# Order of three instruction groups in the two-layer attention and FFN kernel: intra-tile products, one reciprocal, one top-k step

## The chip, the cores and the metric

The kernel runs on one core of a Trainium2 chip. The metric is the device time of one execution in microseconds. A core has TensorE (PE, with its weight loads shown as PEld), VectorE (DVE), ScalarE (ACT), GpSimd (POOL) and the SyncE queue for transfers. Each engine works through its own list of instructions in order, and the lists meet only at semaphores.

## The reference, cut to what matters

The input u has 2 sequences of 1024 tokens, 256 wide. Layer 0 adds a gated linear recurrence and a sparse FFN; layer 1 adds a causal linear attention with 16 heads and a gated FFN with table weights (688 wide).

```python
# layer 0, FFN: keep the 102 largest of 1024 hidden values of each token
z = xn @ ternary(W_syn).T + b_syn
thresh = top_k(z, 102)[0][:, -1:]
hidden = where(z >= thresh, relu(z), 0)
out = layernorm(xn + hidden @ ternary(W_out).T + b_out)
# layer 1, attention, per head (es = exp(s), enz = 1 / cumsum(es))
A  = where(mask, q @ k.T * scale, 0)
ok = enz * (A @ es)
W2 = where(mask, (softmax(ok) * enz) @ es.T, 0)
o  = W2 @ v                       # then rms norm, gate, Wo
# layer 1, FFN
h = silu(x @ gate.T) * (x @ up.T);  y = h @ down.T
```

## The kernel before

After a prologue (both recurrences, weights, tables) the kernel walks over 16 tiles of 128 tokens. Each tile has four groups g = 0 to 3 of four heads. The past of a sequence is held in running sums: `s_qk` (sum of k times es), `csum` (sum of es) and `s_v` (sum of es times v). Within a tile the causal products are 128 x 128.

Each engine has a function `step(i, g)` with its list for tile i and group g, written out by hand; `tiles` runs it in a loop. Three stages overlap in one step: the current group (`now`), the group before it (`prv`), and the one before that (`prv2`); the projections are those of the next group (`nxt`). A wait names the semaphore (`unit(engine, semaphore, i, g)`).

**PE in one step.** Transposes of q and k; the sum for `csum`; transposes of the softmax weights and of es; in g = 0 the down product of the FFN of the tile before. Then in g = 0 the gate product and in g = 3 the up product (`ffn`, 36 matmuls). Then the intra-tile product A of the current group into bank 4 (`p_a`), in g = 3 the transpose `l0_xT`, the product W2 of the group before (`p_w2`). `scores()` multiplies the masked A with es and k with es (`p_ok`, `p_su`); it stands right after W2 in g = 0 and 3, and after the q and k projections in g = 1 and 2. Then come the output transposes (L744), the product with v, the Wo product, the s product, the sum for `s_v` (`p_s2`), and the projections of gate and v. Step g = 1 ends with three pieces of layer 0 for later tiles: `l0_hT` (L511), which waits for the thresholded hidden values (`z_hid`), `l0_z` and `l0_out`.

**DVE in one step.** The mask of A (L1347, `v_a`), the mask of W2 (L1351, `v_w2`), in g = 0 the three products of the FFN with its tanh (L1358), in g = 3 the three products with up (L1343, ahead of the masks), the reciprocal of the denominators (L1364, `v_enz`), the two halves of the rotary product (L1307, L1308), the sum into `s_qk` (L1378), the score scaling (L1381, L1383), the sum into `s_v` (L1398), a clip (L1403), a small reciprocal (L1406), the gate (L1416). Between them stand the 25 steps of the top-k of a later tile, each a MAX8 (L1030) or a MATCH_REPLACE8 (L1027), dealt out by `TOP_OF` over g = 2, 3, 0, 1; the calls `some(n)` issue the next n of the group's share. The last share ends in g = 1, where `l0_hidden` (L1036, L1038) thresholds the hidden values and sets `z_hid`.

ACT evicts and applies tanh and exp (L956 is the tanh of the FFN gate, L973 the softmax exp, L832 the copies). POOL does the rotary sums (L1550, L1551) and small element-wise work.

All matmuls but those of `L511`, `L642`, `L661`, `L666`, `L495`, `L524` and `L744` (transposes) have line L489, the helper `mm`.

Of the kernel before, what the change touches and what calls it, by code (L numbers as in the profile page):

```python
# [20 lines left out]
ALU = mybir.AluOpType  # L21
# [3 lines left out]
P = 128  # L25
# [6 lines left out]
GH = 4  # L32
# [20 lines left out]
N_TOP = 2 * ROUNDS  # L53
# [2 lines left out]
F_PARTS = ((P, 0, 0, 3 * P, 0), (P, 1, 0, 2 * P, 3), (LAST, 1, 2 * P, P, KI - 1))  # L56
V_F = 2 * len(F_PARTS)

TOP_OF = {2: (0, 6), 3: (6, 14), 0: (14, 23), 1: (23, N_TOP - 1)}
TOP_FIRST = 8  # L60
TOP0_AT = 27
Z_BANKS = (7, 4)
# [8 lines left out]
def reached(eng, sem, tile, per_tile, nth):  # L71

    value = tile * per_tile + nth
    if isinstance(value, int) and value <= 0:
        return
    eng.wait_ge(sem, value)


def unit(eng, sem, tile, group, nth=1, per_unit=1):

    reached(eng, sem, tile, GROUPS * per_unit, group * per_unit + nth)
# [12 lines left out]
def build(nc, a, out):  # L94
    with ExitStack() as ctx:
        def sb(name, shape, dt=F32):
            return ctx.enter_context(nc.sbuf_tensor(name, shape, dt))

        def sem(name):
            return ctx.enter_context(nc.semaphore(name))  # L100

        bank = ctx.enter_context(nc.psum_tensor("bank", [P, 8, 512], F32))
# [11 lines left out]
        w_gate, w_up = (x.rearrange("p s (k o) -> p s k o", k=KD) for x in lut_f16)  # L114
# [6 lines left out]
        tri = sb("tri", [P, P])  # L121
# [13 lines left out]
        csum = sb("csum", [P, HEADS * M])  # L135
# [28 lines left out]
        def cut(words):  # L164
            v = arena[:, used[0]:used[0] + words]
            used[0] += words
            return v
# [9 lines left out]
        enz = cut(256)  # L177
        am = cut(512)
# [78 lines left out]
        g_pr = sem("g_pr")  # L257
# [72 lines left out]
        c_cs = sem("c_cs")  # L330
        v_enz = sem("v_enz")
        p_esT = sem("p_esT")
        c_esT = sem("c_esT")
        p_a = sem("p_a")
        v_a = sem("v_a")
        p_ok = sem("p_ok")
# [18 lines left out]
        p_gate = sem("p_gate")  # L355
        p_up = sem("p_up")
# [28 lines left out]
        def parts(i, g):  # L385


            if not isinstance(i, int):
                return (True,) * 6
            n, end = GROUPS * i + g, GROUPS * TILES  # L390
            return 0 <= n < end, n + 1 < end, 0 < n <= end, 1 < n <= end + 1, i + 1 < TILES, i + 2 < TILES
# [95 lines left out]
        def _(pe):  # L487
            def mm(o, lhsT, rhs, start, stop):
                return pe.matmul(o, lhsT, rhs, start=start, stop=stop)  # L489
# [31 lines left out]
            def l0_xT(j):  # L521
                reached(pe, z_v, j, VZ, VZ)
                for k in range(KD):
                    ins = pe.transpose(bank[:, 3, k * P:(k + 1) * P], norm[:, k * P:(k + 1) * P], ident[:])  # L524
                ins.then_inc(z_x2t, 1)
# [109 lines left out]
            def step(i, g):  # L635
                now, nxt, prv, prv2, tile1, tile2 = parts(i, g)
# [37 lines left out]
                    ins.then_inc(p_down, 1)  # L674
                if now:
                    unit(pe, c_qkT, i, g, 2, 2)
                if g == 0 and now:
                    ffn(w_gate, 0, p_gate)
                if g == 3 and now:
                    ffn(w_up, 0, p_up)  # L680
                if now:

                    unit(pe, c_v, i, g)
                    if g == 2 and tile2:
                        reached(pe, z_sb, i + 2, 2, 2)
                    for h in range(GH):
                        ins = mm(bank[:, 4, h * P:(h + 1) * P], qkT[:, 512 + h * P:512 + (h + 1) * P], qkT[:, h * P:(h + 1) * P], True, True)
                    ins.then_inc(p_a, 1)
                if g == 3 and tile1:
                    unit(pe, c_cs, i, g)  # L690
                    l0_xT(i + 1)
# [122 lines left out]
            def ffn(w, first, done):  # L814

                for c in range(KI):
                    r = P if c < KI - 1 else LAST
                    n = 0
                    for xs, ws in ((0, 0), (1, 0), (0, 1)):
                        for k in range(KD):  # L820
                            ins = mm(bank[0:r, first + c // 3, (c % 3) * P:(c % 3 + 1) * P], w[:, ws, k, c * P:c * P + r], x_f16[:, xs, k * P:(k + 1) * P], n == 0, n == 5)
                            n += 1
                ins.then_inc(done, 1)
# [175 lines left out]
        def _(dve):  # L999
            tt, ts, stt = dve.tensor_tensor, dve.tensor_scalar, dve.scalar_tensor_tensor  # L1000

            def l0_xn(j):
                reached(dve, l_x, j, 16, 16)
                reached(dve, z_t, j, 1, 0)
                reached(dve, z_xnb, j, 1, 0)
                ts(xn[:], x_in[:], mean1[:, bass.ds(j, 1), 0:1].rearrange("p a b -> p (a b)"), rstd1[:, bass.ds(j, 1)], ALU.subtract, ALU.mult).then_inc(z_xn, 1)
# [7 lines left out]
            def l0_top(j, steps):  # L1014

                for n in steps:
                    r, strike = n // 2, n % 2
                    if n == 0:
                        reached(dve, z_sb, j, 2, 2)
                    else:  # L1020
                        reached(dve, z_top, j, N_TOP, n)
                    src = z if r == 0 else zw
                    if strike:
                        if n == 1:
                            reached(dve, z_hT, j, 1, 0)
                        apart(dve)
                        dve.match_replace(out=zw, in_to_replace=top8[:, r % 2, :], in_values=src, imm_value=LOW).then_inc(z_top, 1)  # L1027
                    else:
                        apart(dve)
                        dve.max(out=top8[:, r % 2, :], in_=src).then_inc(z_top, 1)  # L1030
# [197 lines left out]
            def x_low(j):  # L1228

                reached(dve, z_hi, j, 1, 1)  # L1230
                stt(x_f16[:, 1, :], bank[:, 3, 0:D], X_SCALE, x_f16[:, 0, :], ALU.mult, ALU.subtract).then_inc(z_lo, 1)
# [68 lines left out]
            def rope(i, g):  # L1300
                unit(dve, p_qk, i, g)
                unit(dve, g_rope, i, g, 0, 2)
                unit(dve, c_o, i, g - 3, 5, 5)
                v = bank[:, 0:2, :].rearrange("p b (h a m) -> p (b h) a m", a=2, m=64)
                cos = rope_now[:, None, None, 0:64].to_broadcast([P, 2 * GH, 2, 64])
                sin = rope_now[:, None, None, 64:128].to_broadcast([P, 2 * GH, 2, 64])
                tt(t1.rearrange("p (h a m) -> p h a m", a=2, m=64), v, cos, ALU.mult).then_inc(v_rope, 1)  # L1307
                tt(t2.rearrange("p (h a m) -> p h a m", a=2, m=64), v[:, :, ::-1, :], sin, ALU.mult).then_inc(v_rope, 1)  # L1308

            def heads(x, n):  # L1310
                return x.rearrange("p (h m) -> p h m", h=GH)
# [4 lines left out]
            def step(i, g):  # L1316
                now, nxt, prv, prv2, tile1, tile2 = parts(i, g)
# [3 lines left out]
                if (g in (2, 3) and tile2) or (g in (0, 1) and tile1):  # L1321
                    j, top = i + (2 if g in (2, 3) else 1), list(range(*TOP_OF[g]))

                def some(n):

                    l0_top(j, top[:n])
                    del top[:n]

                if g == -1:
                    j, top = 1, list(range(TOP_FIRST, TOP_OF[3][1]))  # L1330
                if g == 2 and tile2:
# [2 lines left out]
                    l0_norm(i + 1, 0)  # L1334
                if g == 0 and tile2:
                    l0_xn(i + 2)
                if g == 3 and now:

                    for n, (r, b, lo, w, k0) in enumerate(F_PARTS):
                        reached(dve, p_up, i, 1, 1)  # L1340
                        reached(dve, v_f, i, V_F, 3)
                        f = f_th[0:r, k0:k0 + w // P, :].rearrange("p k t -> p (k t)")
                        stt(f, f, h_scale[0:r, :], bank[0:r, b, lo:lo + w], ALU.mult, ALU.mult).then_inc(v_f, 1)  # L1343
                if now:
                    unit(dve, p_a, i, g)
                    unit(dve, p_ok, i, g - 1)
                    tt(heads(am, P), heads(bank[:, 4, :], P), tri[:, None, :].to_broadcast([P, GH, P]), ALU.mult).then_inc(v_a, 1)  # L1347
                if prv:
                    unit(dve, p_w2, i, g - 1)
                    unit(dve, p_o, i, g - 2)  # L1350
# [7 lines left out]
                        stt(f, f, 1.0, bank[0:r, b, lo:lo + w], ALU.add, ALU.mult).then_inc(v_f, 1)  # L1358
                if g == 3 and tile1:
                    x_low(i + 1)  # L1360
                if now:
                    unit(dve, c_cs, i, g)
                    unit(dve, g_pr, i, g - 1, 2, 2)
                    dve.reciprocal(enz, csum[:, g * 256:(g + 1) * 256]).then_inc(v_enz, 1)  # L1364

                def next_rope():

                    if g in (3, -1):
                        reached(dve, rope_ld, i + 1 if g == 3 else i, 1, 1)
                    rope(i, g + 1)  # L1370

                if nxt and g not in (0, 3):
                    next_rope()
                    some(1)
                if now:
                    unit(dve, p_su, i, g)
# [259 lines left out]
```

## Time and profile before

| quantity | value |
|---|---|
| median of three runs (lowest, highest) | 1549.8 us (1549.23, 1551.27) |
| profiled execution | 1550.44 us |
| its span, first to last instruction | 1548.5 us |
| mean granted TensorE clock | 0.980 |
| PE busy, DVE busy | 1436.8 us, 1265.2 us |
| ACT busy, POOL busy | 591.6 us, 628.7 us |

Times are in microseconds from the first instruction of the span. A row of a timeline gives start, duration, engine, line and operation, what is written and read, and how often; the bracket holds idle time of the engine just before it and what ended it. The tile that starts its first mask at 616.61 is tile 5 and stands for the others.

### The profile page before, as it was taken

How to read it: one execution, taken by the hardware profiler on the slowest of the kernel's cores; microseconds unless marked ns; L12 is line 12 of the kernel's file. 1: busy time of each engine (PE TensorE's matmuls, PEld its weight loads, DVE VectorE, ACT ScalarE, POOL GpSimd, SP SyncE). 2: the span in 40 equal slices, each digit the busy share in tenths (PEclk: the TensorE clock that was granted, in tenths of full speed). 3: DMA queues.
4: the chain of work that ended last, by engine and by line, in shares of the span. 5: the costliest groups of instructions: out<-in, count | busy, mean ns of one | idle time of the engine just before them, and what ended most of it. 6: DMA issues, size and time to landing. Idle time of an engine off the chain costs nothing.

```text
span 1548.5 us, 29284 instructions
## 1 busy us (share of the span) xinstructions
PE 1436.8 (93%) x9996; PEld 1028.2 (66%) x9996; DVE 1265.2 (82%) x1888; ACT 591.6 (38%) x1852; POOL 628.7 (41%) x749
## 2 busy tenths in 40 slices
PE   3777589999999999999999999999999999998997
PEld 2333257777776767676777767676777777776776
DVE  7999888878888888888887978888988888887442
ACT  2134523334433434343334434343433344433343
POOL 2102434344534344444444443444544444433343
PEclk9999789999999999999999999999999999999999
DMA  9050000000000000000000000000000000000000
GB/s 327 31 167 28 7 1 8 1 12 0 10 0 7 3 3 7 3 7 2 8 0 10 0 7 3 3 7 3 7 0 10 0 10 0 7 1 4 1 5 4
DMA packets 20303, 27.68 MB, mean 18 GB/s; under 512 B 2277, under 2 KB 18329, under 8 KB 19242
## 3 DMA queue, kind: packets, MB, share of 16 engines
q1 hardware_dynamic: 20266, 27.20, 5.2%
q8 instruction: 22, 0.36, 0.1%
q14 instruction: 15, 0.12, 0.0%
HBM read 23.00 MB, written 4.19 MB: 18 GB/s over the span
## 4 chain that ended last, share of the span: by engine, by line
PE 65%; DVE 25%; issue 7%; ACT 1%; DVEq 1%; DMA 0%; POOL 0%; POOLq 0%; SPq 0%; ACTq 0%
PE bank L489 58%; DVE zbuf L1027 7%; DVE top L1030 4%; PE bank L642 3%; DVE arena L1308 2%; DVE arena L1347 2%; DVE arena L1146 1%; PE bank L744 1%; DVE arena L1364 1%; PE bank L511 1%; ACT arena L973 1%; DVE w_f L1109 1%; DVE arena L1307 1%; PE bank L661 1%; PE bank L666 1%
## 5 line engine op out<-in xcount | busy, mean ns | idle before, releaser
L489 PE MATMUL bank<-arena 128*128 128x128 f32 (+3 forms) x3072 | 400.4, 286 | 19.6 <-DVE arena L1347 17.1
L489 PEld LDWEIGHTS bank<-arena 128*128 128x128 f32 (+2 forms) x3072 | 331.6, 184 | 72.9 <-issue 47.3
L832 ACT ACTIVATE arena<-bank 128x512 f32<-128x512 f32 (+2 forms) x400 | 203.1, 541 | 446.6 <-PE bank L744 337.6
L489 PE MATMUL bank<-w_f,x_f 128*128 128x512 f16 x1536 | 357.1, 381 | 8.3 <-ACT arena L832 7.1
L1030 DVE MAX8 top<-zbuf 128x8 f32<-128x1024 f32 x208 | 254.8, 1225 | 22.5 <-DVE zbuf L1027 6.0
L489 PEld LDWEIGHTS bank<-w_f,x_f 128*128 128x128 f16 x1536 | 141.6, 98 | 176.7 <-issue 14.1
L1550 POOL TENSOR_TENSOR arena<-arena 128x512 f32<-128x512 f32 x64 | 81.5, 1273 | 403.3 <-DVE arena L1308 365.9
L1027 DVE MATCH_REPLACE8 zbuf<-top,zbuf 128x1024 f32<-128x1024 f32 x192 | 232.2, 1209 | 0.0
L489 PE MATMUL bank<-wo,arena 128*128 128x256 f32 x512 | 129.6, 397 | 0.7 <-ACT arena L832 0.7
L1538 POOL TENSOR_SCALAR small<-small 128x4 f32<-128x4 f32 x64 | 12.3, 193 | 287.7 <-ACT arena L949 287.7
L973 ACT ACTIVATE arena<-arena,small 128x64 f32<-128x64 f32 x256 | 85.6, 337 | 70.4 <-DVE small L1383 70.4
L1347 DVE TENSOR_TENSOR arena<-bank,tri 128x512 f32<-128x512 f32 x64 | 43.7, 683 | 84.1 <-PE bank L489 84.1
L1364 DVE RECIPROCAL arena<-csum 128x256 f32<-128x256 f32 x64 | 111.4, 1741 | 0.0
L489 PEld LDWEIGHTS bank<-wo,arena 128*128 128x128 f32 x512 | 93.3, 192 | 18.9 <-ACT arena L832 0.9
L489 PE MATMUL bank<-s_qk,arena 128*128 128x64 f32 x512 | 99.8, 277 | 0.0
L1307 DVE TENSOR_TENSOR arena<-bank,rope_now 128x1024 f32<-128x1024 f32 x64 | 77.4, 1210 | 27.1 <-PE bank L489 27.1
L1560 POOL TENSOR_TENSOR arena<-arena 128x512 f32<-128x512 f32 x64 | 81.3, 1270 | 35.8 <-ACT arena L832 35.8
L982 ACT ACTIVATE arena<-arena 128x256 f32<-128x256 f32 x64 | 26.7, 417 | 147.9 <-DVE arena L1403 147.9
L1551 POOL TENSOR_TENSOR arena<-arena 128x512 f32<-128x512 f32 x64 | 81.2, 1269 | 0.0
L489 PEld LDWEIGHTS bank<-s_qk,arena 128*128 128x128 f32 x512 | 78.5, 194 | 0.0
L1308 DVE TENSOR_TENSOR arena<-bank,rope_now 128x1024 f32<-128x1024 f32 x64 | 77.7, 1214 | 0.0
L949 ACT ACTIVATE arena<-arena 128x128 f32<-128x128 f32 x256 | 76.0, 316 | 0.0
(198 smaller groups left out, 2364.6 us busy)
## 6 DMA issues: line engine op xcount, KB each, us to landing
wo<-in_u SPq DMA_DIRECT2D x4, 512.0 KB, 6.1
x_in<-in_u SPq DMA_DIRECT2D x16, 128.0 KB, 2.1
w_f<-in_wqT SPq DMA_DIRECT2D x2, 1024.0 KB, 6.4
w_f<-in_wvT SPq DMA_DIRECT2D x2, 1024.0 KB, 5.8
xy_scratch<-wo SPq DMA_DIRECT2D x4, 512.0 KB, 10.7
wo<-in_woT SPq DMA_DIRECT2D x1, 2048.0 KB, 8.2
xy_in<-xy_scratch SPq DMA_DIRECT2D x16, 128.0 KB, 2.1
result<-x_in SPq DMA_DIRECT2D x16, 128.0 KB, 1.7
```

The costliest lines, as they stand in the source:

```text
L489: return pe.matmul(o, lhsT, rhs, start=start, stop=stop)
L832: return act.activation(o, i_, ACT.Copy, scale=scale)
L949: act.activation(t1[:, w * P:(w + 1) * P], o_sb[:, w * P:(w + 1) * P], ACT.Square, accum_out=small[:, 4, w:w + 1]).then_inc(c_o, 1)
L973: act.activation(x, x, ACT.Exp, bias=small[:, 0, h:h + 1], scale=-1.0, accum_out=small[:, 1, h:h + 1]).then_inc(c_soft, 1)
L1027: dve.match_replace(out=zw, in_to_replace=top8[:, r % 2, :], in_values=src, imm_value=LOW).then_inc(z_top, 1)
L1030: dve.max(out=top8[:, r % 2, :], in_=src).then_inc(z_top, 1)
L1307: tt(t1.rearrange("p (h a m) -> p h a m", a=2, m=64), v, cos, ALU.mult).then_inc(v_rope, 1)
L1308: tt(t2.rearrange("p (h a m) -> p h a m", a=2, m=64), v[:, :, ::-1, :], sin, ALU.mult).then_inc(v_rope, 1)
L1364: dve.reciprocal(enz, csum[:, g * 256:(g + 1) * 256]).then_inc(v_enz, 1)
L1550: tt(half(qk, 0), half(t1, 0), half(t2, 0), ALU.subtract).then_inc(g_rope, 1)
L1551: tt(half(qk, 1), half(t1, 1), half(t2, 1), ALU.add).then_inc(g_rope, 1)
L1560: tt(to, o, sg[:, (g - 1) % 2, :].rearrange("p (q b n) -> p b q n", b=2, q=2), ALU.mult).then_inc(g_osg, 1)
```

## The change

Four edits, no instruction added or removed:

1. On PE the product A stands ahead of the gate product in g = 0 and ahead of the up product in g = 3.
2. On DVE the mask of A stands ahead of the up products (L1343) in g = 3.
3. On DVE in g = 0 the reciprocal L1364 stands between the mask of A and the mask of W2, instead of after L1358.
4. The top-k shares change: g = 0 has 8 steps instead of 9, g = 1 has 3 instead of 2. In g = 0 one of the 8 now stands between L1358 and the sum into `s_qk`, so that the tail of g = 0 has 2 steps instead of 4.

```diff
-TOP_OF = {2: (0, 6), 3: (6, 14), 0: (14, 23), 1: (23, N_TOP - 1)}
+TOP_OF = {2: (0, 6), 3: (6, 14), 0: (14, 22), 1: (22, N_TOP - 1)}
@@ tensor engine
-                if g == 0 and now:
-                    ffn(w_gate, 0, p_gate)
-                if g == 3 and now:
-                    ffn(w_up, 0, p_up)
                 if now:
                     unit(pe, c_v, i, g)
...
                     ins.then_inc(p_a, 1)
+                if g == 0 and now:
+                    ffn(w_gate, 0, p_gate)
+                if g == 3 and now:
+                    ffn(w_up, 0, p_up)
@@ vector engine
+                if now:
+                    unit(dve, p_a, i, g)
+                    unit(dve, p_ok, i, g - 1)
+                    tt(heads(am, P), ...).then_inc(v_a, 1)
+                def denominator():
+                    unit(dve, c_cs, i, g)
+                    unit(dve, g_pr, i, g - 1, 2, 2)
+                    dve.reciprocal(enz, ...).then_inc(v_enz, 1)
+                if now and g == 0:
+                    denominator()
                 if g == 3 and now:
...
-                if now:
-                    unit(dve, p_a, i, g)
-                    unit(dve, p_ok, i, g - 1)
-                    tt(heads(am, P), ...).then_inc(v_a, 1)
                 if prv:
...
-                if now:
-                    unit(dve, c_cs, i, g)
-                    unit(dve, g_pr, i, g - 1, 2, 2)
-                    dve.reciprocal(enz, ...).then_inc(v_enz, 1)
+                if now and g != 0:
+                    denominator()
...
                 if nxt and g not in (0, 3):
                     next_rope()
                     some(1)
+                if g == 0:
+                    some(1)
```

## Rows read from the trace of the kernel before

**Rows 1.** Windows, tile 5: length; busy PE, PEld, DVE, ACT, POOL; clock; DMA share, GB/s.
```profile
616.61:700.74 84.13, 82.42 (x602) 60.67 (x603) 71.68 (x106) 33.08 (x113) 37.28 (x46) 1.00 0.02 5
```
**Rows 2.** Waits: who waited for whom, us in total, times, longest.
```profile
DVE arena L1347 <- PE bank L489: 84.1, 33, 8.2
PE bank L489 <- DVE arena L1347: 17.1, 30, 2.9
```
**Rows 3.** Chain that ended last, tile 5.
```profile
624.27 1.21 DVE arena L1308
```
**Rows 4.** Timeline of PE, tile 5, g = 0: gate, A with W2, scores.
```profile
613.18 2.29 PE L489 MATMUL bank<-x_f,w_lut 128*128 128x128 f16 x36
615.41 1.80 PE L489 MATMUL bank<-arena 128*128 128x128 f32 x16
617.43 0.30 PEld L489 LDWEIGHTS bank<-arena 128*128 128x128 f32 x2 [0.41 <-issue]
```
**Rows 5.** Timeline of DVE, tile 5, g = 0 to the first mask of g = 1.
```profile
616.61 0.69 DVE L1347 TENSOR_TENSOR arena<-bank,tri 128x512 f32<-128x512 f32 x1 [2.67 <-PE bank L489]
...
618.95 1.74 DVE L1364 RECIPROCAL arena<-csum 128x256 f32<-128x256 f32 x1
620.61 0.35 DVE L1378 TENSOR_TENSOR s_qk<-s_qk,bank 128x256 f32<-128x256 f32 x1
...
623.13 1.23 DVE L1307 TENSOR_TENSOR arena<-bank,rope_now 128x1024 f32<-128x1024 f32 x1 [0.25 <-PE bank L489]
...
634.85 1.21 DVE L1027 MATCH_REPLACE8 zbuf<-top,zbuf 128x1024 f32<-128x1024 f32 x1
...
637.35 0.67 DVE L1347 TENSOR_TENSOR arena<-bank,tri 128x512 f32<-128x512 f32 x1
```
**Rows 6.** Timeline of ACT, tile 5: the tanh of the gate.
```profile
615.52 1.19 ACT L956 ACTIVATE arena<-bank,scales 128x384 f32<-128x384 f32 x3 [2.87 <-PE bank L489]
```
**Rows 7.** Timeline of PE, q and k projections and scores, g = 1 and g = 2.
```profile
632.99 1.80 PE L489 MATMUL bank<-arena 128*128 128x128 f32 x16
634.72 2.76 PE L489 MATMUL bank<-w_f,x_f 128*128 128x512 f16 x12
...
638.41 0.39 PE L489 MATMUL bank<-s_qk,arena 128*128 128x64 f32 x2
...
658.88 2.76 PE L489 MATMUL bank<-w_f,x_f 128*128 128x512 f16 x12
...
661.65 0.39 PE L489 MATMUL bank<-s_qk,arena 128*128 128x64 f32 x2
```
**Rows 8.** Timeline of PE and DVE, tile 5, end of g = 1.
```profile
645.49 0.66 PE L489 MATMUL bank<-arena 128*64 128x128 f32 x8
646.20 0.42 DVE L1398 TENSOR_TENSOR s_v<-s_v,bank 128x256 f32<-128x256 f32 x1 [0.28 <-PE bank L489]
646.79 2.77 PE L489 MATMUL bank<-w_f,x_f 128*128 128x512 f16 x12 [0.64 <-ACT arena L832]
...
647.12 2.05 DVE L1038 SCALAR_TENSOR_TENSOR zbuf<-zbuf,thr 128x1024 f32<-128x1024 f32 x1
```
**Rows 9.** Timeline of PEld, tile 5, g = 3, first load of the scores.
```profile
678.49 0.30 PEld L489 LDWEIGHTS bank<-arena 128*128 128x128 f32 x2 [0.30 <-DVE arena L1347]
```
**Rows 10.** Windows in tiles 7 and 8, columns as in Rows 1.
```profile
805.60:809.00 3.40, 2.73 (x24) 2.59 (x24) 3.40 (x5) 0.00 (x0) 0.59 (x1) 0.99 0.00 0
809.00:812.40 3.40, 3.40 (x19) 3.18 (x20) 3.40 (x6) 0.60 (x1) 1.49 (x2) 0.51 0.00 0
...
894.30:901.10 6.80, 6.80 (x34) 6.17 (x34) 6.01 (x9) 2.46 (x10) 2.50 (x2) 0.50 0.00 0
```
**Rows 11.** Timeline of DVE, first masks of tiles 7, 8 and 9.
```profile
784.87 0.69 DVE L1347 TENSOR_TENSOR arena<-bank,tri 128x512 f32<-128x512 f32 x1 [2.66 <-PE bank L489]
...
870.01 0.69 DVE L1347 TENSOR_TENSOR arena<-bank,tri 128x512 f32<-128x512 f32 x1 [1.11 <-PE bank L489]
...
957.78 0.69 DVE L1347 TENSOR_TENSOR arena<-bank,tri 128x512 f32<-128x512 f32 x1 [2.67 <-PE bank L489]
```

More of the change, by code:

```diff
@@ L1336, in step @@
                     l0_xn(i + 2)
+                if now:
+                    unit(dve, p_a, i, g)
+                    unit(dve, p_ok, i, g - 1)
+                    tt(heads(am, P), heads(bank[:, 4, :], P), tri[:, None, :].to_broadcast([P, GH, P]), ALU.mult).then_inc(v_a, 1)
+                def denominator():
+                    unit(dve, c_cs, i, g)
+                    unit(dve, g_pr, i, g - 1, 2, 2)
+                    dve.reciprocal(enz, csum[:, g * 256:(g + 1) * 256]).then_inc(v_enz, 1)
+                if now and g == 0:
+                    denominator()
                 if g == 3 and now:
@@ L1343, in step @@
                         stt(f, f, h_scale[0:r, :], bank[0:r, b, lo:lo + w], ALU.mult, ALU.mult).then_inc(v_f, 1)
-                if now:
-                    unit(dve, p_a, i, g)
-                    unit(dve, p_ok, i, g - 1)
-                    tt(heads(am, P), heads(bank[:, 4, :], P), tri[:, None, :].to_broadcast([P, GH, P]), ALU.mult).then_inc(v_a, 1)
                 if prv:
@@ L1360, in step @@
                     x_low(i + 1)
-                if now:
-                    unit(dve, c_cs, i, g)
-                    unit(dve, g_pr, i, g - 1, 2, 2)
-                    dve.reciprocal(enz, csum[:, g * 256:(g + 1) * 256]).then_inc(v_enz, 1)
+                if now and g != 0:
+                    denominator()
                 def next_rope():
```

## The prediction, as put on record before the run

> **What bounds the kernel now.** First the windows of one tile. Tile 5 lasts 84.13, and PE is busy for 82.42 of it, DVE for 71.68 [rows 1]. A busy PE is pipelined, so this alone doesn't prove that PE sets the pace; the waits say more. DVE sits idle 84.1 in all before the mask of A, waiting for PE; the other way round, PE stands 17.1 in 30 waits for that same mask [rows 2]. Two waits per tile in 15 tiles make 30, so one list is late at one place and early at another. The chain shows where they change over: from the rotary product of g = 0 (L1308, 624.27) to about 646 it runs through DVE, the rest of the tile through PE [rows 3]. The timeline explains it. In g = 0 DVE idles 2.67 until A is there (616.61), then works without a hole worth naming (0.25 at 623.13) to the first mask of g = 1 at 637.35 [rows 5]. PE has had A of g = 1 ready since about 632.99 + 1.20 = 634.19 (the 1.20 is what g = 0 shows from the first matmul of A at 615.41 to its mask at 616.61) [rows 4, 5, 7]. So PE loses time because DVE comes 3 us late to g = 1, while DVE has 2.67 to spare one group earlier.
>
> **Prices of the stalls in a tile.** Three stalls are on the path.
>
> g = 0, scores. Where nothing is waited for, A and W2 take 634.72 - 632.99 = 1.73 until the next matmul [rows 7]. In g = 0 A starts at 615.41, so the scores could start at 617.14; they start at 617.43 [rows 4]. Lost: 0.29.
>
> g = 1, scores. From the first projection matmul to the first matmul with s_qk: 638.41 - 634.72 = 3.69 in g = 1 and 661.65 - 658.88 = 2.77 in g = 2 [rows 7]. Lost: 0.92.
>
> g = 3, scores. The weight load idles 0.30 for the mask [rows 9]. In g = 0 the same idle is 0.41, of which 0.29 was lost [rows 4, 7], so 0.12 is the normal step. Lost: 0.18.
>
> **Edit 1, A ahead of gate and up.** No work is added. In g = 0 A starts at 613.18 instead of 615.41 and the gate's 36 matmuls follow; W2 stays where it is. The seams between the groups change in kind; I take 0 and bound it by 0.15 either way per tile and place, half of the 0.29 found above, as no row shows such a seam alone. The mask of A then starts at 613.18 + 1.20 = 614.38 instead of 616.61 and ends at 615.07, 2 us before the scores. The 0.29 goes, in all 16 tiles: 16 x 0.29 = 4.6. In g = 3, with edit 2, the mask comes before the up products and no longer behind them, and 16 x 0.18 = 2.9 goes. L1343 then runs behind the up matmuls, later than now by the mask's place at most (0.69 [rows 5]); its readers are the projections of that step, a score block later, and the down product of the next tile.
>
> The gate comes 0.9 later by A's length (half of the 1.73), so its tanh starts near 616.4 and ends near 617.6 [rows 6]. L1358 could run from 617.87 only, since the mask of W2 stands before it. The cover is 0.25; without it each 0.1 moves L1358 and the two things behind it, which have 0.06 to spare before p_su.
>
> **Edit 3, the reciprocal between the masks.** It costs 1.74 [rows 5], and W2 ends at 615.41 + 1.80 = 617.21 whatever DVE does, so its mask starts at about 617.27 [rows 4]. From 615.07 to 616.8 DVE would be idle: the reciprocal is hidden there, and 1.66 leaves the later list (618.95 to 620.61). If A were late again, it would push the mask of W2 and price itself at up to 1.66 per tile.
>
> **Edit 4, one top-k step early, one moved to g = 1.** A step costs 1.25 (half of 637.35 - 634.85) [rows 5]. The one ahead of `s_qk` runs from about 618.86 to 620.1. PE's p_su allows L1378 at about 620.07 (an estimate: the first score load at 617.14, then 12 products, 24 matmuls in two passes, of which the first eight pairs take 0.22 each; now DVE comes at 620.61 and does not wait), so it is covered. The rotary product still waits for PE and comes at 622.85. From there to the mask of g = 1 DVE now needs 637.35 - 623.13 = 14.22; two steps fewer make 11.7, and the mask can start at 634.5, against 636.1 that is needed to have the scores start on time (their unstalled start, 637.11 - 0.29, less 0.7 for the mask). The 0.92 goes whole, with 1.6 to spare. It goes in the 15 tiles 0 to 14 that have top-k work: 15 x 0.92 = 13.8.
>
> In g = 1 one step more stands before the sum into `s_v`. PE's p_s2 now lets L1398 start at 646.20, with DVE 0.28 early [rows 8]. With the stalls gone p_s2 comes at 646.20 - 1.21 = 644.99. The DVE list now takes 646.20 - 0.28 - 637.35 = 8.57 from the mask to that turn; started at 634.5 and with 1.25 more it is ready at 644.3. So PE still decides, by 0.7.
>
> **Where the third stall goes.** PE idles 0.64 before the gate projection of g = 1, waiting for the copy behind the softmax exps [rows 8]. These come 2.9 earlier, so this wait ends. But L1038 hangs on p_s2: L1398, then the thresholding from 647.12 for 2.05, so z_hid is due 649.17 - 646.20 = 2.97 after p_s2 lets L1398 go, before and after [rows 8]. The transposes L511 wait for that. PE arrives there 0.64 sooner and waits 0.64 there. I count 0 for it; 0.64 x 15 = 9.6 would be the gain if L511 did not wait.
>
> **The clock.** In tile 7 PE has the stalled stretch 805.60 to 809.00 (2.73 busy of 3.40), and right behind it the granted clock is 0.51, the 1.2 GHz level, for 3.40; in tile 8 the same happens for 6.80 [rows 10]. Other tiles stay at 2.4 GHz. Tile 7 lasts 870.01 - 784.87 = 85.14, that is 1.01 over 84.13; tile 8 lasts 87.77, 3.64 over [rows 1, 11]. Tile 11 has one spell like that of tile 7. I take these away with the stall of g = 1, since g = 0, 2 and 3 with the same kinds of matmul show no spell: 1.0 + 3.6 + 1.0 = 5.7. Bounds: 0 if they stay, and a loss if new ones come. The Trainium skill, "TensorE: Matmul & The Clock Gate", section "A second HAM failure mode: psum-queue depth-cycling", says that brief frequent pauses between groups of matmuls are enough to make the clock swing. By it the spells go with the pause, as I count; by it too the new pause before L511 could bring others.
>
> **Sum.** 4.6 + 2.9 + 13.8 + 5.7 = 27.0. From 1550.4 of the profiled execution: 1523.4. The median of the runs is 0.6 below it, so 1523. A plain tile should last 84.13 - 1.39 = 82.74.
>
> **Rivals.**
> - *Spells stay or reappear elsewhere* (at the pause before L511). Some tiles fall, others not, by no rule that these rows show. Without the 5.7: 1528. Chance 0.17.
> - *The stall of g = 1 is only partly removed*, because L1358, the early top-k step and p_su stand within 0.1 to 0.3 of each other, or because L1398 becomes DVE-bound and the extra step (1.25) delays z_hid. Half of 13.8 and of the spells: 1533. Chance 0.10.
> - *L511 does not wait*, or the seams are cheaper: up to 9.6 more, 1514 to 1519. Against it the 2.97 of L1038. Chance 0.08.
> - *DVE is the bound, and nothing changes.* DVE is busy 71.68 of 84.13 with no instruction less, and PE's weight loads only 60.67 [rows 1]. Against it: 2.67 of DVE idleness in g = 0 [rows 5], which is the very thing used. Time 1550; chance 0.05. The Trainium skill, "Perfetto Trace Analysis", section "Identifying the Most-Contended Engine", judges PE by its weight loads and not by its matmuls. By that rule DVE would be the most contended engine here, and an edit without less DVE work should give nothing.
> - *Slower.* The pause before L511, right behind narrow matmuls as the one in g = 1 is, draws a half-clock spell in most tiles. A spell of tile 8's size costs 3.64 - 1.0 = 2.6 (1.0 of it was a longer wait); 15 of them 39, against 21.3 gained: 1568. It decides from 1.5 per tile on; at 1.0 per spell it would still be faster. Chance 0.04; another 0.02 for a slower DVE list.
>
> **How the numbers follow.** My case, 1519 to 1527, has 0.54. To hold 8 in 10 the range takes in the spells (1528), most of the half-removed stall and the upper part of the cheaper seams: 1516 to 1534. Within 0.2% of the time before is about what a measurement can tell from no change. Faster by more than that: 0.54 + 0.17 + 0.10 + 0.08, and a little from DVE-bound: 0.90; same 0.04; slower 0.06.
>
> **What the profile after would show.** Masks of A one tile apart by 82.7 in plain tiles. In g = 0 the mask of A some 2.2 before that of W2's place, the reciprocal directly behind it, the first score load with no wait for L1347. In g = 1 no wait of PE for L1347 and none for the L832 copy, but 0.6 to 0.7 before L511. In g = 3 the mask ahead of L1343. No clock of 0.5 behind the scores of g = 1. Wrong would be: PE still waiting for L1347 in g = 1, or L1398 with no idle before it, or more spells.

## The result and the profile after

The changed kernel takes 1515.69 us in the median of its first four runs (1510.04 to 1518.02), the kernel before 1550.11 (1549.23 to 1551.27). The ratio is 0.9771, 95% interval 0.9751 to 0.9791: 2.3% faster. The forecast was 1523 with a range from 1516 to 1534, so the time lies just below the range, 7 us under the number. In a second timing, five runs, the changed kernel had 1512.69 (1510.09 to 1517.73), ratio 0.9762 (0.9741 to 0.9784). The median of all nine is 1514.2.

The profiled execution took 1510.04, with a span of 1508.2. The engines do the same work as before; only PE's idle time went:

```profile
PE 1421.8 (94%) x9996; PEld 1019.6 (68%) x9996; DVE 1260.8 (84%) x1888; ACT 592.3 (39%) x1852; POOL 627.5 (42%) x749
```

The window of the same tile 5, columns as in [rows 1]: 2.03 shorter, PE busy for nearly all of it, DVE busy as long as it was (71.68 before).

```profile
601.80:683.90 82.10, 81.97 (x604) 60.69 (x602) 71.34 (x107) 33.11 (x112) 37.21 (x47) 1.00 0.02 5
```

The waits. The mask of A is now L1340. DVE's idleness before it fell from 84.1 to 53.6 [rows 2]. PE's 17.1 in 30 waits for it are gone; a single wait of 0.6 is left, in tile 0. In their place the loads of the transposes L511 wait 8.3 for L1038, in 13 waits:

```profile
DVE arena L1340 <- PE bank L489: 53.6, 33, 5.9
PEld bank L511 <- DVE zbuf L1038: 8.3, 13, 0.8
PEld bank L489 <- DVE arena L1340: 0.6, 1, 0.6
```

The chain through tile 5 answers to [rows 3]. Where DVE, and at its end ACT with the softmax exps, carried it from 623 to 646, it is now on DVE for 2.8 in g = 1 only:

```profile
620.14 7.00 PE bank L489 x52
627.13 0.44 PE bank L744 x4
627.58 4.70 PE bank L489 x34
...
632.30 0.06 DVE s_v L1406
...
632.97 0.17 DVE small L1414
...
633.21 1.82 DVE zbuf L1038
...
635.08 1.09 PE bank L511 x8
636.17 4.37 PE bank L489 x28
```

DVE from g = 0 to g = 1, against [rows 5]. L1345 is the reciprocal, L1359 the mask of W2, L1386 the sum into `s_qk`:

```profile
601.80 0.69 DVE L1340 TENSOR_TENSOR arena<-bank,tri 128x512 f32<-128x512 f32 x1 [0.44 <-PE bank L489]
602.40 1.74 DVE L1345 RECIPROCAL arena<-csum 128x256 f32<-128x256 f32 x1
604.66 0.69 DVE L1359 TENSOR_TENSOR arena<-bank,tri 128x512 f32<-128x512 f32 x1 [0.52 <-PE bank L489]
605.27 1.06 DVE L1366 SCALAR_TENSOR_TENSOR arena<-arena,bank 128x384 f32<-128x384 f32 x3
606.26 1.21 DVE L1030 MAX8 top<-zbuf 128x8 f32<-128x1024 f32 x1
607.40 0.40 DVE L1386 TENSOR_TENSOR s_qk<-s_qk,bank 128x256 f32<-128x256 f32 x1
...
610.16 1.22 DVE L1307 TENSOR_TENSOR arena<-bank,rope_now 128x1024 f32<-128x1024 f32 x1 [0.37 <-PE bank L489]
...
621.57 0.68 DVE L1340 TENSOR_TENSOR arena<-bank,tri 128x512 f32<-128x512 f32 x1
...
632.30 0.42 DVE L1406 TENSOR_TENSOR s_v<-s_v,bank 128x256 f32<-128x256 f32 x1 [0.42 <-PE bank L489]
...
633.21 1.81 DVE L1038 SCALAR_TENSOR_TENSOR zbuf<-zbuf,thr 128x1024 f32<-128x1024 f32 x1
```

The mask comes 2.86 ahead of W2's, the reciprocal fills that hole, and from the rotary product to the mask of g = 1 DVE needs 11.41 instead of 14.22, two top-k steps less.

PE in g = 1 of the changed kernel: the first projection matmul, the first matmul with `s_qk`, and then the end of the step, with ACT's copy of v (L990, which sets the semaphore c_v):

```profile
621.75 2.76 PE L489 MATMUL bank<-w_f,x_f 128*128 128x512 f16 x12
...
624.51 0.39 PE L489 MATMUL bank<-s_qk,arena 128*128 128x64 f32 x2
...
631.59 0.66 PE L489 MATMUL bank<-arena 128*64 128x128 f32 x8
632.18 2.76 PE L489 MATMUL bank<-w_f,x_f 128*128 128x512 f16 x12
...
634.98 0.69 ACT L990 ACTIVATE arena<-bank,scales 128x512 f32<-128x512 f32 x1 [0.61 <-PE bank L489]
635.07 0.86 PEld L511 LDWEIGHTS bank<-ident,zbuf 128*128 128x128 f32 x8 [0.62 <-DVE zbuf L1038]
635.08 1.09 PE L511 MATMUL bank<-ident,zbuf 128*128 128x128 f32 x8
635.90 2.36 PEld L489 LDWEIGHTS bank<-t_syn,x_part 128*128 128x128 bf16 x12
636.01 2.75 PE L489 MATMUL bank<-t_syn,x_part 128*128 128x512 bf16 x12
```

and the end of the step in the kernel before, to compare:

```profile
649.22 0.98 PEld L511 LDWEIGHTS bank<-ident,zbuf 128*128 128x128 f32 x8 [0.15 <-DVE zbuf L1038]
649.60 0.69 ACT L990 ACTIVATE arena<-bank,scales 128x512 f32<-128x512 f32 x1 [0.61 <-PE bank L489]
650.51 2.27 PEld L489 LDWEIGHTS bank<-t_syn,x_part 128*128 128x128 bf16 x12 [0.32 <-issue]
650.52 2.76 PE L489 MATMUL bank<-t_syn,x_part 128*128 128x512 bf16 x12
```

From the sum for `s_v` to the first z matmul PE took 650.52 - 645.49 = 5.03 before [rows 8] and takes 636.01 - 631.59 = 4.42 now. These 0.61 per tile were forecast as 0. Two parts can be read off. From the start of `s_v`'s sum on DVE to the load of L511: 649.22 - 646.20 = 3.02 before, 635.07 - 632.30 = 2.77 now, 0.25 less, about the 0.24 by which L1038 is shorter (2.05 and 1.81). From that load to the first z matmul: 1.30 before, 0.94 now, 0.36 less. Before, ACT's copy L990 ended at 650.29, when PE had loaded its last transpose, and the z product (the lines with `t_syn`) waits for c_v as well as for PE's own turn. Now the copy ends at 635.67, and the z product is loaded from 635.90 without a gap. The profile calls the idle time before it "issue" and doesn't name ACT; whether c_v is behind it is what an experiment below asks.

### The profile page after: what moved, and what is told of

Read it like the earlier page. It is cut to its first block, busy times and chain, and to the rows that moved or that the text cites. A ratio compares the mean times of both kernels' runs of the same rounds, so it can differ in the third digit from the quotient of the medians.

```text
span 1508.2 us, 29316 instructions
## 1 busy us (share of the span) xinstructions
PE 1421.8 (94%) x9996; PEld 1019.6 (68%) x9996; DVE 1260.8 (84%) x1888; ACT 592.3 (39%) x1852; POOL 627.5 (42%) x749
## 4 chain that ended last, share of the span: by engine, by line
PE 81%; DVE 14%; issue 3%; POOL 1%; DMA 1%; ACT 0%; DVEq 0%; SPq 0%; POOLq 0%
PE bank L489 72%; PE bank L642 4%; DVE top L1030 2%; DVE zbuf L1027 2%; DVE zbuf L1038 2%; PE bank L744 2%; DVE arena L1146 1%; PE bank L511 1%; PE bank L661 1%; PE bank L666 1%; DVE w_f L1109 1%; DMA wo<-in_u 1%; DVE arena L1183 0%; DVE arena L1308 0%; DVE w_f L1226 0%
## 5 line engine op out<-in xcount | busy, mean ns | idle before, releaser
L489 PE MATMUL bank<-arena 128*128 128x128 f32 (+3 forms) x3072 | 392.6, 283 | 0.9 <-ACT arena L832 0.6
L489 PEld LDWEIGHTS bank<-arena 128*128 128x128 f32 (+2 forms) x3072 | 327.7, 182 | 50.6 <-issue 31.1
L1345 DVE RECIPROCAL arena<-csum 128x256 f32<-128x256 f32 x64 | 111.3, 1740 | 0.0
L1340 DVE TENSOR_TENSOR arena<-bank,tri 128x512 f32<-128x512 f32 x64 | 43.9, 686 | 53.6 <-PE bank L489 53.6
```

## The experiments

The period below is the length of a plain tile, from the first transpose of q and k in one tile to that in the next, read from the trace. A plain tile is one of tiles 1 to 7 and 9 to 13 without a stretch at half clock; its length repeats within 0.02 or 0.03 in each kernel, while the medians spread by several us. Tile 8, where the second sequence starts and the running sums are set to zero, is a case of its own.

| kernel | plain tile, us | median, us (runs) |
|---|---|---|
| before | 84.13 | 1550 |
| order alone | 83.61 | 1540.28 (4) |
| order, reciprocal | 83.61 | 1539.18 (4) |
| order, top-k | 82.54 | 1521.05 (4) |
| changed | 82.10 | 1512.69 (5) |

Where in the tile the time goes is seen from the length of each step, from its first transpose (L642) to that of the next, in the same plain tiles. The last column is the run below in which the up product stands ahead of A again.

| step | before | order alone | order, top-k | changed | up ahead of A |
|---|---|---|---|---|---|
| g = 0 | 22.64 | 22.25 | 22.69 | 22.25 | 22.25 |
| g = 1 | 24.09 | 24.09 | 22.58 | 22.58 | 22.59 |
| g = 2 | 17.06 | 17.06 | 17.06 | 17.06 | 17.06 |
| g = 3 | 20.34 | 20.21 | 20.21 | 20.21 | 20.16 |

The change took 0.39 from g = 0 (forecast 0.29), 1.51 from g = 1 (forecast 0.92) and 0.13 from g = 3 (forecast 0.18). The surplus over the forecast is nearly all in g = 1.

**The changed kernel again.** No edit.

> The changed kernel once more, timed beside the kernel before in more rounds. What is asked is the spread: its first four runs lay between 1510.0 and 1518.0, those of before within 2 us. If the spread comes from half-clock spells, this profile has tiles of 82.1 as the first had and differs only by spells, mostly ahead of tile 1 and in tiles 7, 8, 11 and 14. Median 1512 to 1518.

It came out at 1512.69. Plain tiles last 82.10 again. Its profiled execution is 2.7 longer than the first one, and all of it lies outside the plain tiles: the first transpose of tile 0 at 185.01 instead of 183.15, and from that of tile 15 to the end 90.86 instead of 89.99. In another kernel below with the same plain tile, tile 0 lasts 86.59 instead of 83.97. So what differs between these executions lies in the prologue, tile 0 and the tail, where every profile has stretches at 1.2 GHz of changing length; for the executions without a profile this is argued. The spells expected in tiles 7, 8 and 11 were not there; tile 14 has one in both profiles of the changed kernel, as it had before.

**Order alone.** The changed kernel with this undone:

```diff
-TOP_OF = {..., 0: (14, 22), 1: (22, N_TOP - 1)}
+TOP_OF = {..., 0: (14, 23), 1: (23, N_TOP - 1)}
-                if now and g == 0:
-                    denominator()
-                if now and g != 0:
+                if now:
                     denominator()
-                if g == 0:
-                    some(1)
```

> Edits 1 and 2 alone (A ahead of gate and up, mask of A ahead of L1343); reciprocal and top-k steps as before. Theory (the DVE list sets g = 1, the tail of g = 1 gives the surplus): DVE is in one unbroken piece from the mask of W2 to the scores of g = 1 and gains only 0.1 there, g = 3 gains 0.2, so 0.3 to 0.5 per tile, 1542 to 1547, and the wait of 0.9 before the scores of g = 1 stays. Rival (the surplus of the change over its forecast, 0.64 per tile, comes from cheaper seams between the PE groups): at least 1.1 per tile, 1532 or less.

Plain tile 83.61, 0.52 less, a little more than the 0.3 to 0.5 expected; 1540.28 lies below 1542, and the ratio is 0.9937 (0.9921 to 0.9953). The wait before the scores of g = 1 stays, as the waits view says:

```profile
PE bank L489 <- DVE arena L1340: 12.5, 15, 2.1
```

The 0.29 and 0.18 forecast for g = 0 and g = 3 sum to 0.47 of the 0.52, but not place by place: g = 0 gave 0.39 and g = 3 gave 0.13. The rival, that the surplus of the whole change comes from seams between PE groups, has 0.05 left in all, some 0.10 in g = 0 less 0.05 in g = 3. The expectation gave g = 0 only 0.1, as it took DVE's list to be unbroken from the mask of W2 on. It isn't: DVE stood idle for 0.25 ahead of the rotary product [rows 5], and that goes too when PE comes earlier.

**Order and reciprocal.** As above, but with the reciprocal between the masks.

> Edits 1, 2 and 3 (the reciprocal of g = 0 between the masks), top-k steps as before. Theory: the 1.66 that leaves the DVE list ahead of the rotary product of g = 0 turns into idle time there, since that product waits for PE's projections; behind it the list is as long as before (14.2), so PE still waits in g = 1. Gain per tile 0.4 to 0.6: 1540 to 1544. Rival (each edit is worth its own length): a further 0.9 per tile, all of the g = 1 wait, 1526 to 1530.

83.61 again, ratio 0.9932 (0.9915 to 0.9949): beside the new order, the moved reciprocal is worth nothing. The time it frees lies ahead of a rotary product that waits for PE.

**Order and top-k.** The changed kernel with the reciprocal back behind L1366.

> Edits 1, 2 and 4 (top-k step early and one moved to g = 1), the reciprocal where it was. Theory: the mask of g = 1 is in time (two steps off the list against one more late step ahead of the rotary product, about 1.0 net late there), but DVE enters the rotary product of g = 1 about 1.4 late and its sum into s_v about 0.7 late, so z_hid is late and PE waits about 1.2 before L511 instead of 0.6. Gain 1.1 to 1.6 per tile: 1523 to 1531. Rival (the two DVE edits need each other): nearly nothing, 1540 or more.

82.54, ratio 0.9816 (0.9797 to 0.9835), and 1521.05 lies below the 1523 expected. The gain of 1.59 per tile is at the upper end of the theory, but the place is not the theory's. The mask of g = 1 is in time, the wait before L511 is 0.62 and not 1.2, and g = 1 lasts 22.58 as in the changed kernel. The 0.44 lost against that kernel lies in g = 0: with reciprocal and top-k step both ahead of the rotary product, DVE reaches the sum into `s_v` (here L1404) late there, and PE waits for it before the transposes L495:

```profile
622.24 0.41 DVE L1404 TENSOR_TENSOR s_v<-s_v,bank 128x256 f32<-128x256 f32 x1
622.78 0.43 PE L495 MATMUL bank<-ident,xn 128*128 128x128 f32 x2 [0.22 <-DVE s_v L1404]
...
641.63 0.86 PEld L511 LDWEIGHTS bank<-ident,zbuf 128*128 128x128 f32 x8 [0.62 <-DVE zbuf L1038]
```

With the reciprocal moved as well the tile is 82.10. So the moved reciprocal is worth 0 without the top-k edit and 0.44 with it.

**The z product waits for c_v only at its second bank.** Here in the kernel before.

```diff
-            def l0_z(j):
+            def l0_z(j, late=None):
                 reached(pe, z_part, j, 5, 5)
                 for c in range(2):
+                    if c == 1 and late:
+                        late()
...
-                        unit(pe, c_v, i, g + 1)
-                        l0_z(i + 2)
+                        l0_z(i + 2, lambda: unit(pe, c_v, i, g + 1))
```

> The kernel before with one wait moved: the two banks of the z product of g = 1 are filled one after the other, and only the second waits for ACT to have emptied bank 4 of v (c_v). Theory (the tail of g = 1 had two bounds, z_hid for the transposes L511 and c_v for the z product behind them, and in the kernel before c_v bound): the 0.35 between the last transpose and the first z matmul goes; a plain tile 84.13 becomes 83.75 to 83.85, 1543 to 1546. Rival (that gap is the sequencer's own and has nothing to do with c_v): 84.13 stays, 1548 to 1552.

Plain tile 83.91, 0.22 less; 1547.52, ratio 0.9986 (0.9968 to 1.0003): the medians show no difference, the period does. So PE did wait for c_v there. The size is 0.22 of the 0.35 expected: the loads of the z product start 0.35 earlier, and ahead of the product behind it (`t_out`) the idle time of the loads grows from 0.12 to 0.34. That is named "issue" too, and what it waits for stays open.

**The same in the changed kernel.**

> The same moved wait in the changed kernel. There PE reaches the z product 0.36 later after its projections than before, as it waits 0.62 for z_hid first, and c_v comes in time. Theory: nothing, a plain tile stays within 0.05 of 82.10. Rival: a gain as large as in the kernel before, 81.75.

82.10, no change in a plain tile. The edit that gave 0.22 before gives 0 here: c_v no longer binds. The whole reads 1517.28; its profile spends 4.0 more ahead of tile 0 than the first one of the changed kernel, and 2.6 more in tile 0.

**GpSimd held until z_hid, in the changed kernel.**

```diff
                     unit(pool, p_pT, i, g - 1)
+                    if g == 1 and tile1:
+                        reached(pool, z_hid, i + 1, 1, 1)
                     tt(pr, ox, enz, ALU.mult).then_inc(g_pr, 1)
```

> The changed kernel, with GpSimd's product L1573 of g = 1 held until z_hid is set, so that it runs behind DVE's L1038 and not beside it. Theory of contention (L1038 takes 2.05 or 1.81 beside GpSimd's tensor_tensor and 1.285 alone, as in the prologue): L1038 takes 1.29, L511 waits 0.1 instead of 0.62. Theory of two bounds: c_v then binds the z product, so a plain tile gains only 0 to 0.1 (82.0 to 82.1). Rival (z_hid is the only bound): 81.6, 7 us less in all. Rival (the length of L1038 comes from something else, its operands): 1.81 stays.

L1038 takes 1.28 in every tile, and L511 no longer waits. The plain tile gains only 0.12 (81.98, expected 82.0 to 82.1), ratio 0.9768 (0.9731 to 0.9804), because the gap behind the transposes is back:

```profile
634.85 1.28 DVE L1038 SCALAR_TENSOR_TENSOR zbuf<-zbuf,thr 128x1024 f32<-128x1024 f32 x1
636.21 1.01 PEld L511 LDWEIGHTS bank<-ident,zbuf 128*128 128x128 f32 x8
636.62 0.69 ACT L990 ACTIVATE arena<-bank,scales 128x512 f32<-128x512 f32 x1 [0.61 <-PE bank L489]
637.54 2.27 PEld L489 LDWEIGHTS bank<-t_syn,x_part 128*128 128x128 bf16 x12 [0.32 <-issue]
```

**Both.** The two edits together in the changed kernel.

> Both edits in the changed kernel: GpSimd held until z_hid, and c_v waited for only ahead of the second bank. Theory of two bounds: now both are out of the way, a plain tile lasts 81.55 to 81.65, 0.5 less, and the whole 6 to 8 us less than the changed kernel: 1505 to 1509 where it has 1513. Rival: as much as the sum of the two alone.

Plain tile 81.75, 0.35 less than the changed kernel, where the two alone gave 0.00 and 0.12. 1504.39 (1503.16 to 1509.35), ratio to the kernel before 0.9723 (0.9690 to 0.9757): the fastest of all. The expectation was 81.55 to 81.65, so 0.1 of the gain didn't come; the sum of the two alone, the rival, would have been 81.98. The profile names no other engine that PE waits for in a plain tile now. Idle times of up to 0.34 named "issue" remain, one of them ahead of the `t_out` product as above. Its z product (its lines are shifted by one or two) follows the transposes (L513) without the gap:

```profile
631.77 1.28 DVE L1039 SCALAR_TENSOR_TENSOR zbuf<-zbuf,thr 128x1024 f32<-128x1024 f32 x1
633.12 1.01 PEld L513 LDWEIGHTS bank<-ident,zbuf 128*128 128x128 f32 x8
634.10 2.37 PEld L489 LDWEIGHTS bank<-t_syn,x_part 128*128 128x128 bf16 x12
```

The last four kernels ran once each, so they are compared by the period alone.

**The shares of before with the early step** (`TOP_OF` as before, the rest as changed).

> The changed kernel with the top-k shares of before (9 in g = 0, 2 in g = 1), and still one step early. One step (1.25) fewer is taken off the list between the rotary product of g = 0 and the mask of g = 1: in the changed kernel that mask starts at 621.57 and PE's scores at 624.13 need it by about 623.4, so it has 1.8 to spare, and 0.5 with this. Theory (only lateness beyond the slack counts): a plain tile lasts 82.05 to 82.15. Rival (each half of edit 4 is worth a share): 82.5.

82.18: by 0.03 above what was expected, and far from the rival. That only lateness beyond the slack counts, tile 8 shows from the other side. DVE has more to do there (73.10 busy in the changed kernel, against 71.34), the 0.5 to spare doesn't cover it, and PE waits for the mask in g = 1 again (0.26); that tile lasts 83.21, while it lasts 82.25 in the changed kernel.

**The shares of the change without the early step.**

> The changed kernel with the top-k shares of the change (8 and 3) but no early step: it stands in the tail of g = 0 again. DVE then has 0.37 + 1.2 idle ahead of the rotary product and one step more behind it, the same 0.5 to spare at the mask of g = 1, but one step more in g = 1, where the sum into s_v has 0.42 of idle ahead of it. Theory: the rotary product of g = 1 follows the mask by 3.1, so DVE comes there 1.1 late, and at s_v 0.7 late: 82.1 + 0.4 to 0.7, mainly as a longer wait for z_hid. Rival (the moved step alone carries edit 4): 82.1.

82.66. As expected (82.5 to 82.8): the place of one top-k step is worth 0.56 per tile. PE waits twice, for the copy behind the exps and for z_hid:

```profile
636.61 2.27 PEld L489 LDWEIGHTS bank<-w_f,x_f 128*128 128x128 f16 x12 [0.36 <-ACT arena L832]
...
639.86 0.20 PEld L511 LDWEIGHTS bank<-ident,zbuf 128*128 128x128 f32 x2 [0.97 <-DVE zbuf L1038]
```

**The up product of g = 3 ahead of A again.**

> The changed kernel with the up product of g = 3 ahead of A again on PE; DVE's mask of A still ahead of L1343. The forecast gave 0.18 per tile to g = 3 and put it down to A's place and the mask's place together. By the rows of before the mask could start 1.20 after A's first matmul at 676.36 and be done at 678.25, while the scores can start at 678.31. Theory (the mask's place does it, A's does not): 82.05 to 82.15. Rival (A's place does it): 82.28.

82.06, and so 0.04 shorter than the changed kernel. Step g = 3 lasts 20.16 in every plain tile, 0.18 less than before, where the changed kernel has 20.21. So the mask's place on DVE is worth the whole 0.18, and A's place on PE costs 0.05 of it. A stands behind the 36 matmuls as before, and its mask starts as soon as A is there; before, the up products (here L1355) took 1.25 ahead of it:

```profile
669.36 0.69 DVE L1340 TENSOR_TENSOR arena<-bank,tri 128x512 f32<-128x512 f32 x1 [1.77 <-PE bank L489]
669.97 1.25 DVE L1355 SCALAR_TENSOR_TENSOR arena<-arena,scales,bank 128x384 f32<-128x384 f32 x3
```

**GpSimd held, in the kernel before.**

> The kernel before with GpSimd's L1565 of g = 1 held until z_hid. Theory of contention: L1038 there starts beside GpSimd's L1560 (646.82 to 648.09), not beside L1565, so it still waits for that one and stays at 2.05; L1565 no longer stretches to 1.71. Theory of two bounds: c_v binds the tail anyway. Both give 84.13 for a plain tile. Rival (holding GpSimd back is worth something by itself): 83.6.

84.13, as expected. L1038 stayed at 2.05 in eleven of its sixteen executions (to 0.01), and L1565 no longer takes 1.71 in any.

## Why the prediction was right and where it was wrong

**What bounds the kernel, and the prices of the three stalls: right.** 0.29 and 0.18 were measured together as 0.52 with the order alone, as 0.39 and 0.13. The seams, taken as 0 with a bound of 0.15 either way, came to 0.10 in g = 0 and to 0.05 the other way in g = 3. The 0.92 of g = 1 is gone with all edits: from the first projection matmul to the first with `s_qk` PE takes 2.76 there (621.75 to 624.51), where it took 3.69.

**Edit 1: right in g = 0, a small loss in g = 3.** The 0.18 came from the mask's place on DVE (edit 2) alone, and A's place took 0.05 away, as the run with the up product ahead again shows. The forecast had put the gain down to both.

**Edit 3: right.** The reciprocal is covered: 602.40 to 604.14, and the mask of W2 starts at 604.66 after 0.52 of idle.

**Edit 4: right in its places.** The early step ran in 606.26 to 607.47 and the rotary product still waited for PE (0.37). The mask at 621.57 lay 11.41 behind it, forecast 11.7: a step is 1.40 and not 1.25 of the list (two take 634.85 - 632.04 = 2.81 in the kernel before), as the load of the match values belongs to it. DVE was 0.42 early at the sum into `s_v`, forecast 0.7. But the two DVE edits are no sum of two prices: the reciprocal is worth 0 beside the order alone and 0.44 with the top-k edit.

**"Where the third stall goes ... I count 0": this term was mis-sized.** The step that failed is the sentence that z_hid is due 2.97 after the sum for `s_v`, "before and after", so that the 0.64 saved ahead of the gate projection comes back whole at L511. The wait does move to L511 (forecast 0.64, measured 0.62), but the net is not 0: 0.61 up to the z product, of which 0.59 is left at the end of the step. That the two waits agree is in part luck. PE already waited 0.15 at L511 before, now arrives 0.71 earlier, and z_hid comes 0.25 earlier: 0.15 + 0.71 - 0.25 = 0.61. Two things were taken as fixed that weren't. First, the forecast followed one bound of the tail, z_hid, to L511 and stopped there. The z product behind had a second bound, c_v, which is set by the projections that now start 0.71 earlier, and which cost 0.36 behind the transposes before. That this bound is real is tested: the same moved wait is worth 0.22 before and 0 after, and lifting z_hid alone gives 0.12 while lifting both gives 0.35. The 0.36 itself is read off the two timelines. Second, the 2.05 of L1038 was taken as a duration, while it is partly a wait (last section): 1.81 after the change. 0.61 in 15 tiles is 9.2, and 27.0 + 9.2 = 36.2 taken from 1550.4 gives 1514.2. That the median of the nine runs is the same number is luck to the last digits, as they spread over 8 us; the profiled execution is 4.2 below it.

**The clock: right in size, its cause shown only as a frequency.** Tiles 7, 8 and 11 lost 5.7 before and have lost 0.15 now, but 1.0 of the 5.7 was no clock: in tile 8 DVE has the zeroing of the running sums on its list, and PE waited 1.68 for the mask in g = 1 instead of 0.66. In the profiles of the five kernels that still wait before the scores of g = 1 (before, order alone, order and reciprocal, and the two variants of before), tiles 1 to 13 hold 3, 1, 1, 3 and 2 stretches at 1.2 GHz, ten in 65 tiles. Five of the ten are in tile 8, one in each kernel, right behind its longer wait; the other 60 tiles have five. In the nine profiles whose plain tiles don't have that wait there are none in 117 tiles. One window over tiles 1 to 13 of the changed kernel has a mean clock of 1.00:

```profile
267.12:1334.65 1067.53, 1065.67 (x7802) 788.84 (x7801) 930.00 (x1382) 430.37 (x1456) 483.54 (x599) 1.00 0.02 5
```

The new wait before L511 brings none there, which was one rival and the slower one too. Why a plain tile with the wait gets a spell or not isn't settled: tile 7 has one in three of the five kernels, tiles 6 and 11 in one each. Tile 14 and the ends of the program (prologue, tile 0, tail) keep spells. At these ends lie the 4.2 by which the profiled execution of the changed kernel beats the sum: 1.0 ahead of tile 0, 1.5 in it and 1.7 from tile 15 on.

**The rivals.** That DVE is the bound and nothing changes fell: DVE's work per tile is the same (71.34) and the tile is 2.03 shorter. The share of the weight loads, by which that rival judged PE, was 60.67 of 84.13 and is 60.69 of 82.10 now that the chain runs almost wholly through PE, so here it doesn't show the bound. "L511 does not wait" gave the right time, 1514 to 1519, for a reason that was not so: it waits 0.62, and cheaper seams, its other reason, gave 0.05 net.

## What to carry to other kernels

When a stall is traced to where it goes next, follow every semaphore that the next few instructions wait for, not the last one alone: here a second bound 0.36 behind the first stood in no line of the waits view but as "issue". Moved instructions have no price of their own; write out the slack at each meeting point of the two engines, since here the same reciprocal was worth 0 or 0.44. And a plain tile's period and the lengths of its steps, read from the trace, tell 0.05 us apart where the medians of the whole spread over several us. The lengths of the steps also say where a gain lies: a total that comes out as expected can lie in another place, as with order and top-k.

## What the runs showed of the hardware

The duration of L1038 depends on what GpSimd does. It has two operands in SBUF (both `zbuf`), 128 x 1024. With GpSimd held it takes 1.28. In the changed kernel it starts with GpSimd's L1573 and takes 1.81, and L1576, which comes 0.8 later, takes 1.48 instead of the 0.61 that it takes in the run with GpSimd held:

```profile
633.22 0.72 POOL L1573 TENSOR_TENSOR arena<-arena 128x256 f32<-128x256 f32 x1 [0.62 <-DVE small L1414]
634.02 1.48 POOL L1576 TENSOR_TENSOR arena<-arena,small 128x256 f32<-128x256 f32 x1
```

In the kernel before, L1038 started 0.30 into a GpSimd instruction of 1.27 and took 2.05, and the next one on GpSimd took 1.71 instead of 0.73:

```profile
646.82 1.27 POOL L1560 TENSOR_TENSOR arena<-arena 128x512 f32<-128x512 f32 x1 [1.67 <-ACT arena L832]
648.04 1.71 POOL L1565 TENSOR_TENSOR arena<-arena 128x256 f32<-128x256 f32 x1
```

In both, L1038 ends 1.08 after the end of the GpSimd instruction that ran beside its start (648.09 and 649.17, 633.94 and 635.02), and the next GpSimd instruction ends 0.58 and 0.48 after L1038. So each does nearly all of its work (1.28, 0.73 and 0.61 alone) only after the other has ended. With L1565 held away in the kernel before, L1038 kept its 2.05 where it met L1560. In tiles 7 and 8, where it took 1.81 before, it took 1.28 with L1565 held. The Trainium skill, "SBUF — State Buffer", section "Who interferes with whom", says that a DVE instruction with two SBUF inputs contends with a GpSimd instruction that reads SBUF, that the port pair they share is an exclusive lock, and that the order of issue decides who blocks. The trace agrees: the price for DVE is 0.53 in the changed kernel and 0.77 in the kernel before, and 0.87 and 0.98 for the GpSimd instruction that comes second.
